# Attention over head pairs: three engine loops written out as straight programs

## The edit

The loop over pairs 0 to 6 on ScalarE, VectorE and TensorE becomes a Python loop, which writes out eight copies of the body, with constants in place of the register in the waits. The bodies, their order and the code of the last pair are the same.

```diff
@@ scalar @@
             act.sem_inc(exp_done, MASK_SLOTS)
             take_queries(0, 0)
-            with act.Fori(0, PAIRS - 1) as p:
-                attend(p, False)
-            attend(PAIRS - 1, True)
+            for p in range(PAIRS):
+                attend(p, p == PAIRS - 1)
@@ vector @@
             take_keys(0, 0)
-            with dve.Fori(0, PAIRS - 1) as p:
-                attend(p, False)
-            attend(PAIRS - 1, True)
+            for p in range(PAIRS):
+                attend(p, p == PAIRS - 1)
@@ tensor @@
                     project(0, 0, kind, half)
-            with pe.Fori(0, PAIRS - 1) as p:
-                attend(p, False)
-            attend(PAIRS - 1, True)
+            for p in range(PAIRS):
+                attend(p, p == PAIRS - 1)
```

## The computation

```python
xn = _layernorm(x, axis=-1)
Q = jnp.einsum('bse,ned->nbsd', xn, WQ)
K = jnp.einsum('bse,ned->nbsd', xn, WK)
scores = jnp.einsum('nbsd,nbSd->nbsS', K, Q) / jnp.sqrt(jnp.float32(d))
scores = jnp.triu(scores)
scores = jnp.where(scores == 0, jnp.finfo(jnp.float32).min, scores)
attn = jax.nn.softmax(scores, axis=-1)
v_down = jnp.einsum('nbss,nbsd->nbsd', attn, inp_down)
...
s = inputs + delta_e
g = _silu(ffn(xn))
x = x + s * g
```

## Baseline

| | |
|---|---|
| time, median of 3 runs | 2944.29 us (2939.49 to 2946.34) |
| the profiled execution's own time | 2945.7 us |
| its span | 2943.9 us |
| TensorE busy | 2343.7 us (80%) |
| VectorE busy | 2450.5 us (83%) |
| ScalarE busy | 1359.2 us (46%) |
| idle of ScalarE before Exp (L420), for VectorE's minimum | 123.9 us |
| idle of VectorE before the mask (L595), for ScalarE's sign | 155.4 us |
| mean granted clock of TensorE | 0.903 |

### Profiler output for the unedited kernel

The page is one execution under the profiler, slowest core; times in us unless marked ns, Lnnn a source line. Parts: engine busy times, 40 slices in busy tenths (PEclk is TensorE's granted clock), DMA queues, the critical chain, the costliest instruction groups (busy, mean ns, idle before and its releaser), DMA issues.

```text
span 2943.9 us, 53787 instructions
## 1 busy us (share of the span) xinstructions
PE 2343.7 (80%) x16736; PEld 1596.9 (54%) x16736; DVE 2450.5 (83%) x10804; ACT 1359.2 (46%) x2231; POOL 246.0 (8%) x254
## 2 busy tenths in 40 slices
PE   4878877878787248888878888888888988888879
PEld 2333333333332137676666776666666767667667
DVE  4777777777777789999999999998999989989982
ACT  3877778777788231332323413323234133232331
POOL 0000000000000011010010110100101101011010
PEclk9899889898999669889999998898999988989979
DMA  5000000000010000000000000000000000000000
GB/s 154 5 1 4 4 1 4 1 5 4 1 61 1 4 1 1 10 8 2 9 8 2 9 1 9 8 2 9 8 3 9 1 9 8 2 9 3 7 8 4
DMA packets 36412, 29.63 MB, mean 10 GB/s; under 512 B 22256, under 2 KB 35568, under 8 KB 35824
## 3 DMA queue, kind: packets, MB, share of 16 engines
q1 hardware_dynamic: 36080, 25.73, 2.8%
HBM read 21.53 MB, written 4.19 MB: 9 GB/s over the span
## 4 chain that ended last, share of the span: by engine, by line
DVE 41%; PE 33%; issue 12%; ACT 7%; DVEq 5%; DMA 1%; ACTq 0%; SPq 0%; POOL 0%; POOLq 0%
PE pair L1004 8%; PE pair L1016 7%; DVE hot_p L776 5%; PE pair L895 5%; DVE hot_w L780 5%; PE pair L922 3%; DVE sc L668 3%; DVE best_at L672 3%; DVEq L611 3%; DVE chunks L829 3%; PE pair L1050 3%; ACT sign L405 3%; PE pair L991 2%; DVE best L670 2%; DVE best_at L666 2%
## 5 line engine op out<-in xcount | busy, mean ns | idle before, releaser
L1016 PE MATMUL pair<-wup_sb,chunks 128*128 128x256 f32 x2048 | 511.1, 394 | 124.0 <-DVE chunks L829 91.2
L474 ACT ACTIVATE chunks<-pair 128x512 f32<-128x512 f32 x256 | 152.8, 597 | 963.0 <-PE pair L1004 962.8
L1016 PEld LDWEIGHTS pair<-wup_sb,chunks 128*128 128x128 f32 x2048 | 388.4, 194 | 234.1 <-DVE chunks L829 124.8
L922 PE MATMUL pair<-qT,gates 64*128 64x512 f32 (+3 forms) x1536 | 379.6, 604 | 152.8 <-DVE low_now L614 151.2
L1004 PE MATMUL pair<-xnT,wdT 128*128 (+1 forms) x2048 | 488.4, 381 | 0.0
L420 ACT ACTIVATE masked<-masked,low_now 128x768 f32<-128x768 f32 (+7 forms) x512 | 395.5, 772 | 128.3 <-DVE low_now L614 123.9
L614 DVE CUSTOM_DVE_ANT_0 masked<-pair,sign 128x768 f32<-128x768 f32 (+7 forms) x512 | 388.1, 758 | 67.6 <-issue 0.5
L1004 PEld LDWEIGHTS pair<-xnT,wdT 128*128 128x128 f32 x2048 | 386.7, 191 | 68.0 <-issue 19.8
L460 ACT ACTIVATE gates<-pair 128x512 f32<-128x512 f32 x256 | 270.7, 1058 | 266.2 <-PE pair L991 265.9
L991 PE MATMUL pair<-hot_w,hot_p 80*128 80x32 f16 x8192 | 253.2, 181 | 164.7 <-DVE hot_w L780 163.8
L991 PEld LDWEIGHTS pair<-hot_w,hot_p 80*128 80x128 f16 x8192 | 237.5, 100 | 247.0 <-DVE hot_w L780 213.9
(11 more groups left out here) (116 smaller groups left out, 2845.6 us busy)
## 6 DMA issues: line engine op xcount, KB each, us to landing
gates<-in_L_attn_inputs_dram SPq DMA_DIRECT2D x4, 1024.0 KB, 9.5
wup_sb<-in_L_ffn_W_down_dram SPq DMA_DIRECT2D x1, 4096.0 KB, 18.8
wup_sb<-in_L_ffn_W_up_dram SPq DMA_DIRECT2D x1, 4096.0 KB, 12.7
x_in<-in_L_attn_inputs_dram SPq DMA_DIRECT2D x16, 256.0 KB, 2.7
out_dram<-y SPq DMA_DIRECT2D x16, 256.0 KB, 2.2
wvu_sb<-in_L_attn_WV_up_dram SPq DMA_DIRECT2D x1, 1024.0 KB, 18.6
wvd_sb<-in_L_attn_WV_down_dram SPq DMA_DIRECT2D x2, 512.0 KB, 18.5
wqk<-in_L_attn_WQ_dram SPq DMA_DIRECT2D x16, 64.0 KB, 1.9
```

Source lines behind the costliest of these rows:

```text
L922: last = nc.tensor.matmul(pair[k][:, c + at:c + at + m], kT[h * D:(h + 1) * D, odd, i * P:(i + 1) * P], qT[h * D:(h + 1) * D, odd, i * P + ...
L1016: last = nc.tensor.matmul(pair[3][:, j * 512:j * 512 + E], gated[:, s % 2, f % UNIT, j * P:(j + 1) * P], wup_sb[:, f, :], start=(f == 0), ...
```

## Timing with the edit

The edit cost 1.1% of the run time.

| | before | after |
|---|---|---|
| time, median of 4 runs each | 2943.61 us (2939.49 to 2946.34) | 2973.67 us (2968.52 to 2982.58) |
| ratio to before | | 1.0106, 95% interval 1.0079 to 1.0134 |
| span of the profiled execution | 2943.9 us | 2972.6 us |
| end of the attention, read at the first instruction of GpSimd behind it | 986.3 us | 956.3 us |
| experts' stage, from the first Exp of the weights to the last | 2809.1 - 1040.1 = 1769.0 us | 2837.9 - 1010.1 = 1827.8 us |

What follows compares the result with a forecast made beforehand. The attention was taken as bound by a ring of waits between engines, none saturated. Six steps' 23.7 us plus half to two thirds of other turns' excess gave 27 us less: 2917 us, between 2910 and 2926.

Steps and rivals of the forecast that it cites:

- The experts' stage behind is the same code and keeps its time.: Experts' stage, behind the attention: its code is unchanged, so its time was forecast to stay the same.
- The strongest way to the other side: Engine programs grow; fetching them or shifted experts' loop code costs some 35 us or more: about 2955 us; slower, chance 0.03.
- It also shows that straight code is fetched fast enough: Attention's last pair, already straight code: step turn of 27.61 us taken to show fetch keeps up on all three engines.
- The gain in the attention, 27 us of at most 30: Attention, 24 turns around six jumps: 662.6 us instead of 692.6 at most, 27 us less expected.
- the forecast 23.7: Attention, six steps between pairs: each turn falls from 31.56 to 27.61 us, 3.9 us each, 23.7 us in all.
- 6.3 us of excess: Attention, turns other than the six steps: excess put down to TensorE's lower clock after the pause; half to two thirds counted.
- The pause of 1.88 us and the table load of 1.28 us: ScalarE at each of six attention jumps: idle 1.88 us, then an activation table load of 1.28 us; both should go.
- The jumps of TensorE and VectorE are hidden behind ScalarE's: Attention, jumps back between pairs: only ScalarE's was taken to cost time; nothing was counted for the other two.
- the sum's 27 us: Attention total: 23.7 us from six steps plus half to two thirds of the other turns' excess, 27 us less expected.

## Looking back

### Why the prediction was wrong

The prediction was 2917 us, 27 us less than before, and the kernel took 2973.7 us, 30 us more.

**The main cause.** The slowdown comes from where the code of a later, untouched loop has come to lie. TensorE's code is fetched in packets of 16.4 KB. Writing out its attention loop moved the head of its experts' loop to just before the end of such a packet. After each jump back TensorE runs one product and then waits for the next packet (2.05 us at one of them): at all 13 jumps the second product starts 2.5 to 3.3 us behind the first, where before had 0.3 to 0.6. Then it runs at a lower granted clock (0.61 in the mean over the 8 us from the head, where before had 0.85). A middle group of the experts' stage takes 122.5 us instead of 118.05; 13 of them make 58 of the 59 us lost. Two runs show it from both sides. Forty instructions without effect, put in front of that stage in the changed kernel, brought it to 2920.7 us. The kernel before, all its loops kept and its code moved by 200 instruction places with small products in a stretch in which TensorE waits, took 2994.9 us, where without them it took 2946.5.

**The step that failed: "The experts' stage behind is the same code and keeps its time."** Same instructions are not the same code, if they stand at another address and are jumped to. The stage went from 1769.0 to 1827.8 us. The prediction had not worked out where the head would land, and the trace of before alone does not say where a packet ends; but it did show that the jump is a place where TensorE waits for its own instructions: 13 waits, 32.7 us in total. The strongest way to the other side named a shift of this code, at 2955 us; it should have had far more than 3 chances in 100, as the moved loop jumps back 13 times and the place was left to luck.

**"It also shows that straight code is fetched fast enough": right.** The written-out attention ran turns of 27.0 to 27.5 us for the most part, where its last pair before had 27.4 to 27.8. With ScalarE's and VectorE's loops alone written out the kernel took 2922.6 us.

**The gain in the attention, 27 us of at most 30: right in kind, a little small.** The attention ended at 956.3 instead of 986.3 us, 30.0 us earlier. The six turns with a step from one pair to the next gave 23.6 us, against the forecast 23.7. The 18 turns between them gave 9.8 us, where the prediction had seen 6.3 us of excess and counted half to two thirds of it; some 3.4 us were lost in the turns ahead and behind. The prediction put this excess down to TensorE's lower clock after the pause. The granted clock from 55 to 980 us did rise, from 0.90 to 0.95, but no run shows that this is the reason. The pause of 1.88 us and the table load of 1.28 us went as read.

**"The jumps of TensorE and VectorE are hidden behind ScalarE's": half right.** TensorE's is: with only its loop written out the attention ended 1.4 us later than before. VectorE's is not hidden, it lies beside ScalarE's and is nearly as long. With only ScalarE's loop written out VectorE stood idle for 2.67 us behind its own jump, the attention ended 10 us earlier instead of 28 to 30, and the kernel took 2934.7 us, where before took 2946.5. With ScalarE's and VectorE's both written out the attention ended 28.3 us earlier. So the sum's 27 us came near the 30 with this step wrong, and that is luck: the change happened to write out both. VectorE's loop alone was not tried.

**What stays open.** No run separates the wait from the lower clock behind it in the 4.5 us of a group. By the distance from the first product to the second, 2.79 us in the mean where before had 0.36, the wait is some 2.4 us of them; in the rest of the round the granted clock is at its lower level (1.2 GHz) for 23.9 us instead of 18.4, and how much of that the wait brings about is open. The changed kernel with forty instructions more, and before itself, also have slow products behind a jump without a second wait. Of the 58.8 us some 2.5 to 4.4 us do not go with the place of TensorE's loop, and their cause is open. How few instructions must be left in front of the end of a packet for the wait to show was not measured: it showed at two places, two apart, and not 40 behind the later one.

### What to carry to other kernels

When a change adds or removes code in front of a loop, time the stages apart, and look behind each jump for a wait on "issue" after the first one or two instructions; a few harmless instructions in front of the loop settle whether its place is the cause. Where two engines that pass work to each other in loops of their own pay for their jumps at the same time, take out both: here ScalarE's alone brought a third of the gain. Write out a loop only on the engines for whose jump the others wait: here ScalarE's and VectorE's bring it all, and TensorE's brings nothing.

### What the runs showed of the hardware

- A jump back costs TensorE's queue 3.3 to 3.9 us in the experts' loop of before (1810 records a round) and 0.2 us in its attention loop (717 records), around which no packet of q8, the DMA queue that carries TensorE's code, is seen; only the long loop is fetched again in each round.
- ScalarE's jump in the attention is followed by its next register operation after 2.4 us (289.59, 45 ns long, to 292.07), VectorE's after 2.8 us (291.13 to 294.01). Packets of q14, the other queue that carries code, start 0.9 and 1.0 us behind these two jumps (290.5 and 292.1). ScalarE also loads a table of 1283 ns in each round of the loop, seven times in the attention, where the straight code has one load in all.
- The place of a loop's head in the code moved this kernel by 53 us, 1.8%, at equal work. The Trainium skill ("Runtime: NRT & Kernel Launch", section "Instruction fetch mechanics") counts the fetch after a jump among the reasons why kernels prefer full unrolling where possible. The measurement agrees for ScalarE and VectorE (2943.5 to 2922.6 us). It differs for TensorE, whose unrolling alone took the kernel from 2943.5 to 2996.7 us, by way of the next loop; there the measurement decides.
- The Trainium skill ("Runtime: NRT & Kernel Launch", section "Instruction fetch mechanics") also states that the cost of crossing from one block of 16 KiB into the next is mostly hidden. The trace agrees for code that runs on (turns of 27.4 us in either form of the attention) and not for a crossing right behind a jump, which showed as a wait of 2.05 us.
